# A spectral convolution on one core: unit matrix folded into the weight, output tiles in slots of their own

## The chip, the core and the metric

The kernel runs on one core of one Trainium2 chip. TensorE (PE in the rows) does matrix products from SBUF into the eight PSUM banks; its weight loads (PEld) overlap its products. VectorE (DVE) and ScalarE (ACT) can read PSUM, GpSimd (POOL) here copies inside SBUF, and SyncE (SP) issues all the transfers of data, which sixteen DMA engines carry out. The metric is the device time of one execution in microseconds (us).

## The reference, cut to what matters

```python
# x: (16, 256, 256, 64), kernel_real/imag: (20, 20, 64, 64), w_lin: (64, 64)
fft = jnp.fft.rfftn(points, axes=(1, 2))
modes = fft[:, idx1, :20, :]                       # 20 rows of modes, 20 columns
modes = jnp.einsum('xyij,bxyj->bxyi', kernel, modes)
spec = zeros.at[:, idx1, :20, :].set(modes)
ifft = jnp.fft.irfftn(spec, s=(H, W), axes=(1, 2))
return ifft + points @ w_lin.T + points
```

The output is the sum of three terms: the filtered image, a 64x64 linear map of every pixel, and the pixel itself. All is float32. The input is 268 MB and so is the output.

## The kernel before, in words

The program has three stages, and x is read twice.

**Forward stage** (to about 640 us). `forward` on SP streams all of x through the eight slots of `ring` (each slot is one tile: 128 rows h, 32 columns w, 64 channels, 1 MB). TensorE multiplies with small Fourier matrices and keeps only the low modes, which end in `held`.

**Middle stage** (to about 770 us). The modes are mixed with the kernel weights and put into `spec`. The weight `w_lin` is transposed by TensorE (`w_turned`), and ScalarE copies it into `w_two` (L592 to L595).

**Inverse stage** (from about 770 us to the end). There are 16 images of 16 tiles, so 256 tiles. For each tile TensorE runs one pass of `quarter` (L519): it transposes the tile in four groups of four 128x128 blocks (`turn_x` 0 to 3, L478, into banks 0 to 3), computes the last inverse Fourier step (`inverse_h`, L500) into banks 4 to 7 with start=True, prepares the next rows (`inverse_w`, L486, into banks 0 and 1), and then adds the linear map onto the same banks 4 to 7 in two halves (`linear(0)` onto banks 4 and 5, `linear(1)` onto banks 6 and 7, L514). ScalarE copies each transposed group from its bank into `xt` (`take_x`, L606). VectorE takes the result of `inverse_w` out of banks 0 and 1 (`take_group`, L691), and then makes four additions (`add_x`, L697): each reads one of the banks 4 to 7 and the tile x in `ring`, and writes the sum over x in the same slot. GpSimd prepares `copies` and `rows_now`.

Each engine has a program of its own, in a fixed order, and semaphores join them. Those around the change are:

- `added` counts VectorE's additions. TensorE waits at L526, ahead of `turn_x` 3 and `inverse_h`, until all four additions of the tile before are done, since `inverse_h` overwrites banks 4 to 7. SP waits for the four additions of a tile before it stores the tile (L261).
- `stored` counts the finished stores of a slot. Slots 4 to 7 hold both x and the output. SP issues the store of tile j, waits for the store of tile j-1, and then issues the load of tile j+3 into the slot of tile j-1 (L261 to L270).
- `xt_done` counts TensorE's groups of transposes, `xt_in` ScalarE's copies of them. TensorE waits at L531 for all four copies of the tile, ahead of `inverse_w`.
- `unit_done` counts `linear(0)` and `linear(1)`.

Slots 0 to 3 of `ring` hold the buffers of the middle stage and stand empty in the inverse stage.

Of the kernel before, what the change touches and what calls it, by code (L numbers as in the profile page):

```python
# [28 lines left out]
F32 = mybir.dt.float32  # L29
ALU = mybir.AluOpType  # L30

P = 128
H = W = 256
C = 64
# [33 lines left out]
def spectral_conv(nc, x, k_re, k_im, w_lin, t_h, t_w, t_id, t_iw, t_ih, out):  # L68
    NB = x.shape[0]
    BH = NB // 2  # L70
    with ExitStack() as ctx:  # L71
# [46 lines left out]
        credit = sb("credit", [P, 4], F32)  # L118
# [35 lines left out]
        added = sem("added")  # L154
        stored = [sem(f"stored{s}") for s in range(SLOTS_3)]

        def slot(s):
            return ring[:, s * TILE:(s + 1) * TILE]

# [40 lines left out]
        def _(sp):  # L200
# [58 lines left out]
            def inverse(b, first, last):  # L259
                for j in range(TILES):  # L260
                    sp.wait_ge(added, b * UNITS + 4 * (j + 1) + 1)  # L261
                    sp.dma_start(x_tile(out, b, j), slot(SLOTS - SLOTS_3 + j % SLOTS_3)).then_inc(
                        stored[j % SLOTS_3], 16)
                    if (first and j == 0) or (last and j + SLOTS_3 - 1 >= TILES):
                        continue
                    before = (j - 1) % SLOTS_3
                    n = TILES // SLOTS_3 * b + (j - 1) // SLOTS_3 + 1
                    sp.wait_ge(stored[before], 16 * n)
                    j2 = j + SLOTS_3 - 1
                    load_again(b if j2 < TILES else b + 1, j2 % TILES)  # L270

            inverse(0, True, False)
            with sp.Fori(1, NB - 1) as b:
                inverse(b, False, False)
            inverse(NB - 1, False, True)
            for s in range(SLOTS_3):
                sp.wait_ge(stored[s], 16 * TILES // SLOTS_3 * NB)
# [3 lines left out]
        def _(pool):  # L281
            pool.memset(w_nat[:], 0.0).then_inc(w_zeroed, 1)
            pool.memset(copies[:], 0.0)
            pool.memset(credit[:, 0:1], 0.0).then_inc(now_used, 3)
            pool.wait_ge(h_done, NB * (TILES // 2))
# [61 lines left out]
        def _(pe):  # L347
# [171 lines left out]
            def quarter(Q):  # L519

                for t in range(4):
# [4 lines left out]
                    pe.wait_ge(added, 4 * (4 * Q + t) + 1)  # L526
# [3 lines left out]
                    inverse_h(t)  # L530
# [15 lines left out]
        def _(act):  # L546
# [45 lines left out]
            act.wait_ge(w_turned, 1)  # L592
            for e in range(2):
                last = act.copy(w_two[e * C:(e + 1) * C, :], bank[7][e * C:(e + 1) * C, e * C:(e + 1) * C])
# [163 lines left out]
```

## Time and profile before

| | us |
|---|---|
| median of 3 runs | 2293.05 (2292.6 to 2303.97) |
| the profiled execution, its own time | 2296.01 |
| span of the profiled execution | 2294.2 |
| forward stage, DMA busy throughout | to about 640 |
| inverse stage | about 770 to 2294 |
| TensorE busy over the span | 86% |
| VectorE, ScalarE, GpSimd busy | 37%, 34%, 10% |

The profiled execution is 3 us above the median. The inverse stage is two thirds of the time, and its pattern repeats with every tile. The share of DMA is the mean busy share of the 16 DMA engines; in a short window it can read above 1. Shares over the whole span mix the three stages, so the inverse stage is read by itself below.

### The profile page before, as it was taken

What the parts mean: (1) busy time and instruction counts of PE and PEld (TensorE: products, weight loads), DVE (VectorE), ACT (ScalarE), POOL (GpSimd) and SP (SyncE); (2) the same over time, 40 slices, a digit from 0 to 9 for tenths busy, and PEclk for the clock granted to TensorE, in tenths of its full rate; (3) what the DMA queues carried; (4) which work ended last, traced back from release to release, by engine and by line L of the source; (5) the groups of instructions that cost most, each with busy time, mean ns of one, the idle gap of its engine ahead of it and who ended that gap; (6) DMA issues with size and microseconds to landing.
All of it is one profiled execution on the core that took longest, in us unless ns stands there. A gap on an engine that the chain in (4) does not pass through costs nothing. (4 is left out here: it accounts for less than half of the span.)

```text
span 2294.2 us, 126070 instructions
## 1 busy us (share of the span) xinstructions
PE 1984.4 (86%) x56797; PEld 1385.0 (60%) x56797; DVE 847.3 (37%) x1454; ACT 778.2 (34%) x1311; POOL 222.3 (10%) x669
## 2 busy tenths in 40 slices
PE   5767676767789799999999999999999999999998
PEld 1333243333368577777777777777777777777776
DVE  0001010101023344544544454455445444544454
ACT  2323232323323133333333333333333333333333
POOL 0000000000011211111111111111111111111100
PEclk8989898998989799999999999999999999999999
DMA  9999999999967399999999999999999999999998
GB/s 399 421 422 422 422 422 422 422 422 422 422 174 186 114 344 356 356 354 359 355 355 355 358 356 354 358 355 353 356 360 354 355 356 358 355 354 357 357 355 314
DMA packets 163313, 819.56 MB, mean 357 GB/s; under 512 B 64493, under 2 KB 64853, under 8 KB 64981
## 3 DMA queue, kind: packets, MB, share of 16 engines
q1 hardware_dynamic: 163285, 819.16, 95.4%
q8 instruction: 21, 0.34, 0.1%
q14 instruction: 7, 0.06, 0.0%
HBM read 550.67 MB, written 268.44 MB: 357 GB/s over the span
## 5 line engine op out<-in xcount | busy, mean ns | idle before, releaser
L606 ACT COPY xt<-banks 128x512 f32<-128x512 f32 x1024 | 550.7, 592 | 982.2 <-PE banks L478 972.8
L697 DVE TENSOR_TENSOR ring<-banks,ring 128x512 f32<-128x512 f32 x1024 | 636.3, 684 | 87.0 <-PE banks L514 79.4
L478 PE MATMUL banks<-ident,ring 128*128 128x128 f32 x4096 | 561.1, 280 | 82.3 <-DVE ring L697 73.0
L514 PE MATMUL banks<-w_two,xt 64*64 64x64 f32 x32768 | 537.5, 220 | 6.4 <-issue 6.4
L478 PEld LDWEIGHTS banks<-ident,ring 128*128 128x128 f32 x4096 | 441.1, 141 | 163.1 <-issue 144.2
L514 PEld LDWEIGHTS banks<-w_two,xt 64*64 64x64 f32 x32768 | 502.0, 135 | 32.5 <-issue 6.8
L375 PE MATMUL banks<-ring,dft_h 128*32 128x512 f32 x2048 | 291.4, 704 | 185.7 <-DMA ring<-in_x 152.3
L691 DVE COPY held<-banks 117x256 f32 (+1 forms) x272 | 115.5, 424 | 697.7 <-PE banks L486 697.7
L375 PEld LDWEIGHTS banks<-ring,dft_h 128*32 128x32 f32 x2048 | 64.1, 120 | 382.1 <-issue 293.9
L500 PE MATMUL banks<-rows_now,inv_h 21*64 21x512 f32 x4096 | 286.1, 615 | 0.0
L556 ACT COPY spec<-banks 128x512 f32<-128x512 f32 x128 | 132.8, 1038 | 346.4 <-PE banks L375 346.4
L312 POOL COPY copies<-spec 40x42 f32 (+1 forms) x512 | 128.3, 251 | 1055.5 <-PE banks L486 1000.1
L171 DVE COPY spec<-banks 128x336 f32<-128x336 f32 x64 | 47.6, 744 | 442.7 <-PE banks L391 437.8
L486 PEld LDWEIGHTS banks<-inv_w,copies 40*21 40x21 f32 x8704 | 77.6, 98 | 216.5 <-issue 210.4
L486 PE MATMUL banks<-inv_w,copies 40*21 40x64 f32 x8704 | 125.3, 225 | 3.8 <-POOL copies L312 2.2
L321 POOL COPY rows_now<-held 117x512 f32<-117x512 f32 x128 | 78.0, 609 | 258.7 <-DVE held L691 179.0
L410 PEld LDWEIGHTS banks<-dft_w,spec 128*64 128x64 f32 x2688 | 93.9, 137 | 12.7 <-issue 12.7
L410 PE MATMUL banks<-dft_w,spec 128*64 128x80 f32 x2688 | 96.5, 233 | 0.0
L391 PEld LDWEIGHTS banks<-ident,spec 128*128 128x128 f32 x512 | 62.9, 153 | 40.2 <-ACT spec L556 40.2
L500 PEld LDWEIGHTS banks<-rows_now,inv_h 21*64 21x64 f32 x4096 | 59.8, 130 | 43.3 <-issue 43.3
L391 PE MATMUL banks<-ident,spec 128*128 128x128 f32 x512 | 66.7, 294 | 18.1 <-ACT spec L556 18.1
L192 DVE COPY held<-banks 128x200 f32 (+1 forms) x32 | 13.8, 508 | 152.8 <-PE banks L410 152.8
(35 smaller groups left out, 324.7 us busy)
## 6 DMA issues: line engine op xcount, KB each, us to landing
ring<-in_x SPq DMA_DIRECT2D x512, 1024.0 KB, 8.2
out_y<-ring SPq DMA_DIRECT2D x256, 1024.0 KB, 4.8
ring<-in_k_re SPq DMA_DIRECT2D x20, 320.0 KB, 3.5
ring<-in_k_im SPq DMA_DIRECT2D x20, 320.0 KB, 4.2
dft_w<-in_t_w SPq DMA_DIRECT2D x1, 320.0 KB, 18.5
inv_h<-in_t_ih SPq DMA_DIRECT2D x1, 128.0 KB
inv_w<-in_t_iw SPq DMA_DIRECT2D x1, 104.0 KB
ident<-in_t_id SPq DMA_DIRECT2D x1, 64.0 KB, 18.3
```

Of the source, the lines that this page charges most:

```text
L312: pool.tensor_copy(dst, src).then_inc(copies_in, 1)
L375: last = pe.matmul(bank[t % 2][32 * g:32 * g + 32, :], dft_h[:, hh, :], tile[:, :, 16 * g:16 * g + 16], start=hh == 0, stop=hh == 1, tile_ ...
L391: last = pe.transpose(bank[2 + j % 4][:, P * q:P * (q + 1)], hrow[:, c16 * W + wh * P:c16 * W + (wh + 1) * P], ident[:])
L410: last = pe.matmul(bank[6 + k // 6][half * C:(half + 1) * C, at:at + 2 * MODES], hcol[:, (wh * ROWS + m) * C:(wh * ROWS + m + 1) * C], dft ...
L478: last = pe.transpose(bank[half][:, P * q:P * (q + 1)], ring[:, at:at + P], ident[:])
L486: last = pe.matmul(bank[first_bank + r][CLASS * g:CLASS * g + ROWS, cc * WCLASS:(cc + 1) * WCLASS], copies[HALF * r:HALF * r + MODES, v % ...
L500: last = pe.matmul(bank[4 + g][half * C:(half + 1) * C, :], inv_h[rows, hh, half * C:(half + 1) * C], rows_now[rows, par, :], start=True, ...
L514: last = pe.matmul(o, xt[rows, 2 * s + q // 4, at:at + C], w_two[rows, :], start=False, stop=q == UW - 1, skip_group_check=True, tile_posi ...
L556: act.copy(sub(hrow, t * TILE_W, [[1, TILE_W], [W, 16]]), bank[t % 2][:].rearrange("p (w c) -> p w c", c=16)).then_inc(h_evac, 1)
L606: act.copy(xt[:, half, :], bank[half][:]).then_inc(xt_in, 1)
L691: dve.tensor_copy(dst, src).then_inc(b_in, 1)
L697: dve.tensor_tensor(x_unit, sub(bank[4 + 2 * s + r][:], 0, [[1, UW], [UW, C]]), x_unit, ALU.add).then_inc(added, 1)
```

## The change

In the middle stage VectorE now makes `w_two` as the sum of the transposed weight and the unit matrix (`ident`), so that the product in `linear` already holds the pixel itself. ScalarE's two copies there are gone; ScalarE only gives one first credit on a semaphore.

In the inverse stage the output no longer goes over x. The four additions become four plain copies from banks 4 to 7 into slots 0 to 3 of `ring`: VectorE makes those of banks 4, 5 and 6 (`take_out`), ScalarE that of bank 7, after its four `take_x`. `added` is split into `out_dve` and `out_act`. Both engines first wait that the earlier store from that output slot is done (`stored`, with a first credit given by GpSimd).

SP loads tile j+4 into the slot of tile j as soon as the tile is transposed (`xt_done`), then waits for the output copies of tile j and stores it. No load waits for a store any more.

TensorE waits in another place: ahead of `turn_x` 3 only for VectorE's first two copies of the tile before (banks 4 and 5), and in the middle of `inverse_h`, ahead of bank 6, for VectorE's third and ScalarE's one. The wait for `xt` is split too: ahead of `inverse_w` and `linear(0)` for two copies, ahead of `linear(1)` for all four.

```diff
+        def put_out(copy, Q, t, s, r):
+            dst = sub(ring[:], t * TILE + s * 2 * UNIT + r * C, [[2 * C, UW], [1, C]])
+            return copy(dst, sub(bank[4 + 2 * s + r][:], 0, [[1, UW], [UW, C]]))
...
-            def inverse(b, first, last):
+            def inverse(b, last):
                 for j in range(TILES):
-                    sp.wait_ge(added, b * UNITS + 4 * (j + 1) + 1)
-                    sp.dma_start(x_tile(out, b, j), slot(SLOTS - SLOTS_3 + j % SLOTS_3)).then_inc(
-                        stored[j % SLOTS_3], 16)
...
-                    sp.wait_ge(stored[before], 16 * n)
-                    j2 = j + SLOTS_3 - 1
-                    load_again(b if j2 < TILES else b + 1, j2 % TILES)
+                    if not (last and j + SLOTS_3 >= TILES):
+                        sp.wait_ge(xt_done, 4 * (b * TILES + j + 1))
+                        sp.nop(nofuse=True)
+                        j2 = j + SLOTS_3
+                        load_again(b if j2 < TILES else b + 1, j2 % TILES)
+                    sp.wait_ge(out_act, b * TILES + j + 2)
+                    sp.nop(nofuse=True)
+                    sp.wait_ge(out_dve, 3 * (b * TILES + j + 1) + 2)
+                    sp.nop(nofuse=True)
+                    sp.dma_start(x_tile(out, b, j), slot(j % SLOTS_3)).then_inc(stored[j % SLOTS_3], 16)
...
-            def inverse_h(t):
+            def inverse_h(Q, t):
...
                 for g in range(4):
+                    if g == 2:
+                        pe.wait_ge(out_dve, 3 * (4 * Q + t) + 2)
+                        pe.nop(nofuse=True)
+                        pe.wait_ge(out_act, 4 * Q + t + 1)
+                        pe.nop(nofuse=True)
...
-                    pe.wait_ge(added, 4 * (4 * Q + t) + 1)
+                    pe.wait_ge(out_dve, 3 * (4 * Q + t) + 1)
...
-                    pe.wait_ge(xt_in, 4 * (4 * Q + t) + 4)
+                    pe.wait_ge(xt_in, 4 * (4 * Q + t) + 2)
                     pe.nop(nofuse=True)
                     inverse_w(t, 0)
                     linear(0)
+                    pe.wait_ge(xt_in, 4 * (4 * Q + t) + 4)
+                    pe.nop(nofuse=True)
                     linear(1)
...
-            for e in range(2):
-                last = act.copy(w_two[e * C:(e + 1) * C, :], bank[7][e * C:(e + 1) * C, e * C:(e + 1) * C])
-            last.then_inc(w_ready, 1)
+            act.copy(credit[:, 1:2], ident[:, 0:1]).then_inc(out_act, 1)
...
+                    act.wait_ge(stored[t], 16 * Q + 16)
+                    act.wait_ge(unit_done, 2 * (4 * Q + t) + 2)
+                    put_out(act.copy, Q, t, 1, 1).then_inc(out_act, 1)
...
+            for e in range(2):
+                half = slice(e * C, (e + 1) * C)
+                last = dve.tensor_tensor(w_two[half, :], bank[7][half, half], ident[half, half], ALU.add)
+            last.then_inc(w_ready, 1)
...
-                dve.tensor_tensor(x_unit, sub(bank[4 + 2 * s + r][:], 0, [[1, UW], [UW, C]]), x_unit,
-                                  ALU.add).then_inc(added, 1)
+                put_out(dve.tensor_copy, Q, t, s, r).then_inc(out_dve, 1)
...
-                    for s in range(2):
-                        for r in range(2):
-                            add_x(Q, t, s, r)
+                    dve.wait_ge(stored[t], 16 * Q + 16)
+                    for s, r in ((0, 0), (0, 1), (1, 0)):
+                        take_out(Q, t, s, r)
```

The order of one tile on TensorE in the inverse loop, before (the second of the four tiles of a pass; L478 are the transposes, L500 `inverse_h`, L486 `inverse_w`, L514 both halves of `linear`):

```order
L478 MATMUL banks<-ident,ring 128x128 [waits b_in,x_in5]
L478 MATMUL banks<-ident,ring 128x128 x11
L526 ISA
L528 ISA [waits now_in,added]
L478 MATMUL banks<-ident,ring 128x128 [waits copies_in]
L478 MATMUL banks<-ident,ring 128x128 x3
L500 MATMUL banks<-rows_now,inv_h 64x512 x8
L531 REGISTER_ALU
L486 MATMUL banks<-inv_w,copies 21x64 [waits xt_in]
L486 MATMUL banks<-inv_w,copies 21x64 x15
L514 MATMUL banks<-w_two,xt 64x64 x64
```

And the same tile after the change (the lines are now L485, L512, L493 and L526):

```order
L485 MATMUL banks<-ident,ring 128x128 x11
L538 ISA
L540 ISA [waits now_in,out_dve]
L485 MATMUL banks<-ident,ring 128x128 [waits copies_in]
L485 MATMUL banks<-ident,ring 128x128 x3
L512 MATMUL banks<-rows_now,inv_h 64x512 x4
L506 REGISTER_ALU
L508 REGISTER_ALU [waits out_dve]
L512 MATMUL banks<-rows_now,inv_h 64x512 [waits out_act]
L512 MATMUL banks<-rows_now,inv_h 64x512 x3
...
L526 MATMUL banks<-w_two,xt 64x64 x32
L547 REGISTER_ALU
L526 MATMUL banks<-w_two,xt 64x64 [waits xt_in]
```

The work is the same, product for product; only the places and the counts of the waits differ.

The order of two tiles on SP in the inverse loop, before (`stored0` and `stored1` belong to the slot that is loaded):

```order
L262 DMA out_y<-ring 128x2048 [waits added]
L268 ISA
L206 ISA [waits stored0]
L206 DMA ring<-in_x 128x2048
L261 REGISTER_ALU
L262 DMA out_y<-ring 128x2048 [waits added]
L206 ISA [waits stored1]
L206 DMA ring<-in_x 128x2048
```

And after:

```order
L212 ISA [waits xt_done]
L212 DMA ring<-in_x 128x2048
L272 REGISTER_ALU
L274 ISA [waits out_act]
L276 DMA out_y<-ring 128x2048 [waits out_dve]
L268 REGISTER_ALU
L212 ISA [waits xt_done]
L212 DMA ring<-in_x 128x2048
```

Before, a load followed each store at once, behind a wait for an earlier store; now the load of tile j+4 waits for the transposes of tile j alone and stands ahead of the store of tile j.

## Rows read from the trace of the kernel before

**Rows 1.** The page's parts 1 and 2, in part (40 equal slices).

```profile
PE 1984.4 (86%) x56797; PEld 1385.0 (60%) x56797; DVE 847.3 (37%) x1454; ACT 778.2 (34%) x1311; POOL 222.3 (10%) x669
...
PE   5767676767789799999999999999999999999998
...
DMA  9999999999967399999999999999999999999998
GB/s 399 421 422 422 422 422 422 422 422 422 422 174 186 114 344 356 356 354 359 355 355 355 358 356 354 358 355 353 356 360 354 355 356 358 355 354 357 357 355 314
```

**Rows 2.** Busy time by window: of the forward stage, then of the inverse stage.

```profile
core 0: us, PE busy (x) PEld busy (x) DVE busy (x) ACT busy (x) POOL busy (x), PEclk, DMA share, GB/s
100.00:600.00 500.00, 348.30 (x4140) 171.48 (x4140) 46.77 (x74) 152.67 (x174) 0.00 (x0) 0.90 1.01 422
...
1100.00:2200.00 1100.00, 1040.01 (x35890) 779.26 (x35875) 542.57 (x933) 400.25 (x745) 149.05 (x462) 1.00 0.98 356
```

**Rows 3.** Waits from 1100 to 2200 us: waiter, releaser, total us, times, longest.

```profile
ACT xt L606 <- PE banks L478: 690.1, 326, 3.6
DVE held L691 <- PE banks L486: 500.2, 187, 2.9
...
PE banks L478 <- DVE ring L697: 53.5, 185, 0.4
```

**Rows 4.** Timeline of one tile: start, duration, engine, line, what, idle before.

```profile
1503.26 2.48 DVE L697 TENSOR_TENSOR ring<-banks,ring 128x512 f32<-128x512 f32 x4 [0.38 <-PE banks L514]
...
1504.06 1.53 PE L478 MATMUL banks<-ident,ring 128*128 128x128 f32 x12
...
1505.77 0.34 SPq L262 DMA_DIRECT2D out_y<-ring  x1
...
1505.88 0.65 PE L478 MATMUL banks<-ident,ring 128*128 128x128 f32 x4 [0.29 <-DVE ring L697]
1506.30 0.35 SPq L206 DMA_DIRECT2D ring<-in_x  x1
...
1506.46 1.11 PE L500 MATMUL banks<-rows_now,inv_h 21*64 21x512 f32 x16
...
1507.51 0.45 PE L486 MATMUL banks<-inv_w,copies 40*21 40x64 f32 x32
...
1507.88 2.10 PE L514 MATMUL banks<-w_two,xt 64*64 64x64 f32 x128
...
1509.11 2.49 DVE L697 TENSOR_TENSOR ring<-banks,ring 128x512 f32<-128x512 f32 x4 [0.38 <-PE banks L514]
```

**Rows 5.** Groups by line and shape: count, busy us, mean ns, idle before.

```profile
L697 DVE TENSOR_TENSOR ring<-banks,ring 128x512 f32<-128x512 f32 x1024 | 636.3, 684 | 87.0 <-PE banks L514 79.4
L606 ACT COPY xt<-banks 128x512 f32<-128x512 f32 x1024 | 550.7, 592 | 982.2 <-PE banks L478 972.8
L556 ACT COPY spec<-banks 128x512 f32<-128x512 f32 x128 | 132.8, 1038 | 346.4 <-PE banks L375 346.4
L691 DVE COPY held<-banks 117x256 f32 x256 | 108.7, 424 | 689.9 <-PE banks L486 689.9
L177 DVE COPY ring<-banks 128x512 f32<-128x512 f32 x20 | 13.9, 693 | 28.9 <-PE banks L360 28.9
L594 ACT COPY w_two<-banks 64x64 f32<-64x64 f32 x2 | 0.4, 206 | 0.4 <-PE banks L423 0.4
```

**Rows 6.** Transfers from 1100 to 2200 us: issues, KB each, median us to landing.

```profile
out_y<-ring SPq DMA_DIRECT2D x186, 1024.0 KB, 4.8
ring<-in_x SPq DMA_DIRECT2D x186, 1024.0 KB, 6.8
```

**Rows 7.** A store and a load on idle DMA engines: issues, windows, slow stretch; last, a store alone.

```profile
796.16 0.33 SPq L262 DMA_DIRECT2D out_y<-ring  x1
796.54 0.45 SPq L206 DMA_DIRECT2D ring<-in_x  x1
...
796.50:803.25 6.75, 6.60 (x190) 4.70 (x190) 2.03 (x4) 1.75 (x3) 1.11 (x3) 0.76 0.87 313
...
798.75:800.50 1.75, 1.75 (x52) 0.38 (x40) 0.00 (x0) 0.28 (x1) 0.00 (x0) 0.73 0.88 229
800.50:802.75 2.25, 2.10 (x129) 1.97 (x130) 1.53 (x3) 0.00 (x0) 1.11 (x3) 1.00 0.99 411
2290.50:2293.50 3.00, 0.00 (x0) 0.00 (x0) 0.00 (x0) 0.00 (x0) 0.00 (x0) 0.64 0.85 350
```

More of the change, by code:

```diff
@@ L117, in spectral_conv @@
         rows_now = sb("rows_now", [P, 2, UNIT], F32)
-        credit = sb("credit", [P, 4], F32)
+        credit = sb("credit", [P, 8], F32)
         dft_h_in = sem("dft_h_in")
@@ L153, in spectral_conv @@
         unit_done = sem("unit_done")
-        added = sem("added")
+        out_dve = sem("out_dve")
+        out_act = sem("out_act")
         stored = [sem(f"stored{s}") for s in range(SLOTS_3)]
@@ L257, in _ @@
                 load_again(0, j)
-            def inverse(b, first, last):
+            def inverse(b, last):
                 for j in range(TILES):
-                    sp.wait_ge(added, b * UNITS + 4 * (j + 1) + 1)
-                    sp.dma_start(x_tile(out, b, j), slot(SLOTS - SLOTS_3 + j % SLOTS_3)).then_inc(
-                        stored[j % SLOTS_3], 16)
[L264 to L267, printed above, removed]
-                    sp.wait_ge(stored[before], 16 * n)
-                    j2 = j + SLOTS_3 - 1
-                    load_again(b if j2 < TILES else b + 1, j2 % TILES)
[L272 to L275, printed above, removed]
+                    if not (last and j + SLOTS_3 >= TILES):
[8 more added lines that the diff above has]
+                    sp.dma_start(x_tile(out, b, j), slot(j % SLOTS_3)).then_inc(stored[j % SLOTS_3], 16)
+            with sp.Fori(0, NB - 1) as b:
+                inverse(b, False)
+            inverse(NB - 1, True)
             for s in range(SLOTS_3):
-                sp.wait_ge(stored[s], 16 * TILES // SLOTS_3 * NB)
+                sp.wait_ge(stored[s], 16 * TILES // SLOTS_3 * NB + 16)
         @block.gpsimd
@@ L284, in _ @@
             pool.memset(credit[:, 0:1], 0.0).then_inc(now_used, 3)
+            for s in range(SLOTS_3):
+                pool.memset(credit[:, 3 + s:4 + s], 0.0).then_inc(stored[s], 16)
             pool.wait_ge(h_done, NB * (TILES // 2))
@@ L529, in quarter @@
                     turn_x(Q, t, 3)
-                    inverse_h(t)
-                    pe.wait_ge(xt_in, 4 * (4 * Q + t) + 4)
+                    inverse_h(Q, t)
+                    pe.wait_ge(xt_in, 4 * (4 * Q + t) + 2)
                     pe.nop(nofuse=True)
@@ L674, in step @@
                 take_spread(k)
-            dve.memset(credit[:, 2:3], 0.0).then_inc(added, 1)
+            dve.memset(credit[:, 2:3], 0.0).then_inc(out_dve, 2)
+            dve.wait_ge(w_turned, 1)
+            for e in range(2):
+                half = slice(e * C, (e + 1) * C)
+                last = dve.tensor_tensor(w_two[half, :], bank[7][half, half], ident[half, half], ALU.add)
+            last.then_inc(w_ready, 1)
             combine(0)
@@ L691, in take_group, with take_out @@
                 dve.tensor_copy(dst, src).then_inc(b_in, 1)
-            def add_x(Q, t, s, r):
-                at = (SLOTS - SLOTS_3 + t) * TILE + s * 2 * UNIT + r * C
-                x_unit = sub(ring[:], at, [[2 * C, UW], [1, C]])
+            def take_out(Q, t, s, r):
                 dve.wait_ge(unit_done, 2 * (4 * Q + t) + s + 1)
-                dve.tensor_tensor(x_unit, sub(bank[4 + 2 * s + r][:], 0, [[1, UW], [UW, C]]), x_unit,
-                                  ALU.add).then_inc(added, 1)
+                put_out(dve.tensor_copy, Q, t, s, r).then_inc(out_dve, 1)
             for n in range(GROUPS):
```

1 line of the change is left out of this document (removed).

## Prediction, made before the changed kernel was run

> **What bounds the kernel now.** I read the page's slices first [rows 1]. DMA is at 9 tenths nearly everywhere, but at two rates: 422 GB/s while x is only read, about 356 GB/s once the output is written too. TensorE is at 9 tenths only in that second part. So the inverse stage, 256 tiles and some 1500 us, is where the edit acts and where two resources are near their limit at once.
>
> The windows give the sizes [rows 2]. From 1100 to 2200 us TensorE starts 35890 products. A tile has 192 of them as the rows count them (16 transposes, 16 of `inverse_h`, 32 of `inverse_w`, 128 of `linear` [rows 4]), so this is 186.9 tiles, one every **5.885 us**. TensorE is busy for 1040.0/186.9 = **5.564 us** of it, and the clock is granted in full. DMA stands at 0.98 there.
>
> Then the waits [rows 3]. TensorE's only wait of weight in this stretch is L478 for VectorE's L697: 53.5 us in 185 waits, **0.29 us a tile**. It never waits for a load. ScalarE and VectorE wait for TensorE for hundreds of us and have room. The timeline shows the circle that sets the pace [rows 4]: VectorE's four additions start at 1503.26 and last 2.48 us; the last group of transposes starts 0.14 us after their end, at 1505.88; then `inverse_h` 1.11, `inverse_w` and the first half of `linear` follow without a gap, and the next additions start at 1509.11. The circle is 5.85 us long and TensorE's own work fits inside it with 0.29 us to spare. The additions are on the path, not because VectorE is busy but because all four have to end before banks 4 to 7 may be written.
>
> **The change, part by part.**
>
> *The wait on the additions.* The new first wait asks for two copies instead of four additions. They follow `linear(0)`; `linear(1)` (about 1.05, half of the 2.10 in [rows 4]) and twelve transposes (1.53) lie between on TensorE, 2.58 us, against 0.38 + two copies. A VectorE copy of 512 from a bank took 693 ns (L177), the addition 684 [rows 5], so I take 0.69 and no gain from the plain copy: 0.38 + 1.38 = 1.76 us, over 0.8 us early. The wait goes. Ahead of bank 6 the third VectorE copy is done about 0.7 us after the end of `linear(1)` (it queues behind the first two), and TensorE gets there 1.53 + 0.65 + 0.55 = 2.7 us after it. So that wait costs nothing either, as long as a copy stays under some 2 us.
>
> *ScalarE's new copy.* No row shows a ScalarE copy with this pattern (a bank read with a step, 64-element runs written). The nearest are `take_x`, 592 ns, straight, and L556 at 1038 ns, which scatters single elements [rows 5]. I take 0.6 since the writes here are runs, as those of L697 are, on which VectorE loses nothing; the bounds are 0.59 and 1.04. Behind it on ScalarE stand the four `take_x` of the next tile. Counted from the end of `linear(1)`: at worst 0.1 + 1.04 + 4 x 0.59 = 3.5 us. TensorE wants two of them for `inverse_w` at 1.53 + 0.65 + 1.11 = 3.3 us (two are there at 2.3) and all four for `linear(1)` at 3.3 + 0.45 + 1.05 = 4.8 us. Covered by 1 us or more, so the cost is zero; the cover ends if the copy took over 2 us. ScalarE's sum per tile, 3.0 to 3.4 us, is far below 5.5.
>
> *VectorE's sum* falls from four operations to three: 0.42 + 3 x 0.69 = 2.5 us a tile.
>
> *Added waits on TensorE.* Three more waits a tile, with their fillers. The present wait with a filler ahead of `inverse_w` shows no gap: L500 runs from 1506.46 for 1.11 and L486 starts at 1507.51 [rows 4]. I count 0 to 0.1 us together and take 0.03. **TensorE's new floor** is 5.885 - 0.29 + 0.03 = **5.63 us** (5.56 to 5.70).
>
> *The transfers.* The load of tile j+4 now waits only for the transposes of tile j, which end about 2.2 us after `linear(1)` of the tile before, and is wanted over three tiles later; it lands 6.8 us after its issue [rows 6]. Output slots come free as late as four tiles after; a store lands in 4.8 us. Neither is late, so no wait on x or on `stored` appears by latency. What can limit is the capacity. Per tile the DMA engines are busy 0.98 x 5.885 = 5.77 us, and where DMA surely is the limit, in the forward stage, the same share reads 1.01 [rows 2]. If a tile needs the same engine time as now, the floor is 5.77/1.01 = **5.71 us**. A second reading: at 796.16 and 796.54 a store and a load met idle DMA engines [rows 7]; their window gives 0.87 x 6.75 = 5.87, over 1.01 is 5.81 us. That one holds the start and the end of a burst, so it is the upper bound, and I take 5.71. At the rate of pure reads 2.10 MB would need only 4.97 us; the rest is lost in one slow stretch, 1.75 us at 229 GB/s between the store and the load [rows 7], and it stays, since stores and loads still alternate.
>
> *SP.* Load and store change places, and SP waits in order for `xt_done`, `out_act`, `out_dve`. The store of tile j is ready at most 1.2 us after its last product, the next `xt_done` comes at 2.2 us: neither holds up the other.
>
> *Middle stage and ends.* Two ScalarE copies of 206 ns [rows 5] become two VectorE additions of 64x64, ahead of its first `combine`; 0.1 to 0.5 us at most, taken as nothing. The end gains some 1 us: four additions (2.49) after `linear(0)` become one 0.7 us copy after `linear(1)`.
>
> *Sum.* The later of 5.63 and 5.71 is 5.71. 256 x (5.885 - 5.71) = 45 us. On the profiled execution's 2296 that gives 2251, on the median of 2293, 3 us lower, **2248 us**. The additions leave the path, and what is late next is DMA, with TensorE only 0.08 us behind.
>
> *A rule on the bandwidth.* Pure reads here run at 422 GB/s, the mixture at 356 [rows 2]. The Trainium skill (HBM Reference, Specifications (TRN2)) states an effective 358 GB/s per core, and about 425 for a core that streams alone. The 425 agrees with the reads; the mixture sits oddly close to 358, and were that its ceiling the sum would be 2.097/0.358 = 5.86 us a tile, an estimate from that page, instead of 5.71. I treat the ceiling as a rival below.
>
> **The rivals.**
>
> *A: DMA gives way and TensorE sets the pace.* If the slow stretch gets shorter when store and load are issued 1.0 to 1.5 us apart instead of 0.5 (1505.77 and 1506.30 [rows 4]), the tile takes 5.63: 256 x 0.255 = 65 us, **2228 us**; with free waits 5.56, 2211 at the best. For it: store alone needs only 0.85 x 3.00 = 2.55 us [rows 7]. Against it: in a full queue the spacing of the issues no longer sets which packets meet.
>
> *B: the mixture is already at its ceiling.* DMA at 0.98 may be all that a mixture reaches, the 1.01 belonging to reads alone. Then the tile stays between 5.86 and 5.885: **2287 to 2293 us**, no difference. VectorE's wait would turn into waits for x (L485 for the load) and for `stored`. For it: 0.98 and 356 GB/s in every slice [rows 1]. Against: TensorE today never waits for a load, which a full DMA would sooner or later force, and the circle of 5.85 us explains the pace without DMA.
>
> *C: slower, by longer mixing.* Today every store starts after a pause of the DMA engines and the sixteen of them set out together. With loads and stores queued four deep none pauses, they drift apart, and some read x while others write the output for a longer time. Moving at 229 in place of 420 GB/s costs 0.45 us for each us of it. Up to 5.885 - 5.71 = 0.175, that is 0.39 us of longer mixing, it only eats the gain: this is the point from which it decides. With a stretch of 2.5 instead of 1.75 us the tile takes 5.71 + 0.34 = 6.05: 256 x 0.165 = +42 us, **2335 us**. For it: the stretch exists. Against: it is tied to the change from store to load, of which there is still one a tile.
>
> *D: the waits don't go.* ScalarE's copy or the mid wait could be later than I work out, above 2 us a copy. Nothing in the rows comes near. It would leave 2293.
>
> **How the numbers follow.** My forecast (5.71 to 5.81 us a tile, 2247 to 2274) gets 0.41, A 0.19, B 0.20, C 0.17, D 0.03. A measurement of this kernel tells 0.5% from no change, which is 11.5 us: faster means below 2281.6, slower above 2304.5. Faster is forecast and A, 0.60; same is B and D with a small end of C, 0.24; slower 0.16. The range runs from A's 2215 through B to 2303; what is left out is C beyond its mild end and A's best. Within the forecast itself the range is 2240 to 2274.
>
> **What would show it.** In the profile after: no wait of TensorE for VectorE's output copies (below 0.03 us a tile instead of 0.29), VectorE copies near 0.69 and the ScalarE one near 0.6 us; windows of the inverse stage at 1.00 to 1.01 DMA and 367 GB/s, with short waits of TensorE for x. A shows TensorE busy at 98% or more and DMA below 1. B shows 356 GB/s still, with waits for loads or for `stored`. C shows less than 350 GB/s at full share. I would be wrong above all in the engine time of a store and a load in a full queue, which no row of this trace shows.

## The result and the profile after

The changed kernel takes **2173.19 us** (median of 4 runs, 2166.59 to 2174.5) against 2295.82 us for the kernel before (4 runs). The ratio is 0.9455, with a 95% interval of 0.9422 to 0.9488: faster by 5.4%, or 120 us counted from the median of 2293 that the prediction used. I had forecast 2248, a gain of 45 us, with a range of 2215 to 2303. The sign was right, but my gain was less than half of the measured one, and the result lies below the range.

The page after, the lines that answer to [rows 1], and the chain by engine:

```profile
PE 1932.2 (89%) x56797; PEld 1395.2 (64%) x56797; DVE 694.8 (32%) x1200; ACT 898.6 (41%) x1566; POOL 223.5 (10%) x673
...
GB/s 397 421 422 422 422 422 422 422 422 422 422 364 111 186 181 384 387 388 390 386 387 388 388 389 388 388 390 389 387 390 388 389 389 387 388 388 387 389 387 317
...
PE 78%; DMA 17%; issue 2%; ACT 1%; SPq 1%; POOL 0%; DVE 0%; ACTq 0%; DVEq 0%; POOLq 0%
```

The chain that ended last runs through TensorE for 78% of the span; its 17% of DMA are loads. The forward stage is what it was. In the inverse stage 356 GB/s have become 388. The busy times by window, after, in the columns of [rows 2]:

```profile
1100.00:2000.00 900.00, 894.20 (x32052) 699.96 (x32049) 384.97 (x667) 436.04 (x833) 134.97 (x417) 1.00 1.00 388
```

32052 products of 192 a tile are 166.9 tiles, one every **5.39 us** instead of 5.885. 256 x 0.494 = 126 us, so the inverse stage holds all of the gain (121.5 us between the two profiled executions). TensorE is busy for 99.4% of the time. The waits from 1000 to 2100 us, those of VectorE, ScalarE and TensorE that bear on the change (waiter, releaser, total us, times, longest), against [rows 3]:

```profile
DVE held L710 <- PE banks L493: 563.5, 203, 3.1
ACT ring L164 <- PE banks L526: 557.8, 204, 2.8
...
DVE ring L164 <- PE banks L526: 57.7, 153, 0.4
...
PE banks L485 <- issue: 2.4, 15, 0.2
```

Everyone waits for TensorE, and TensorE for nobody: not for the output copies, not for x, not for a free bank. The timeline of one tile after (it answers to [rows 4]):

```profile
1503.29 1.97 PE L485 MATMUL banks<-ident,ring 128*128 128x128 f32 x16
1503.42 0.59 ACT L164 COPY ring<-banks 128x512 f32<-128x512 f32 x1 [2.73 <-PE banks L526]
1503.98 2.05 ACT L617 COPY xt<-banks 128x512 f32<-128x512 f32 x4
1504.52 0.35 SPq L276 DMA_DIRECT2D out_y<-ring  x1
...
1505.18 1.11 PE L512 MATMUL banks<-rows_now,inv_h 21*64 21x512 f32 x16
1505.48 0.34 SPq L212 DMA_DIRECT2D ring<-in_x  x1
...
1507.83 1.89 DVE L164 COPY ring<-banks 128x512 f32<-128x512 f32 x3 [0.38 <-PE banks L526]
...
1508.63 1.97 PE L485 MATMUL banks<-ident,ring 128*128 128x128 f32 x16
```

The sixteen transposes run as one block of **1.97 us**. Before they were twelve in 1.53 us, a stop of 0.29 us, and four in 0.65 us: 2.18 us of busy rows for the same sixteen products. This 0.21 us is in no wait row, and it is the first thing that my sum left out. By group (busy us and mean ns behind the bar, then the idle time before the group), the kernel before and then the one after, 1100 to 2000 us:

```profile
L478 PE MATMUL banks<-ident,ring 128*128 128x128 f32 x2438 | 332.2, 279 | 49.1 <-DVE ring L697 43.9
L478 PEld LDWEIGHTS banks<-ident,ring 128*128 128x128 f32 x2439 | 260.8, 140 | 97.3 <-issue 85.7 <-POOL copies L312 3.8
L486 PEld LDWEIGHTS banks<-inv_w,copies 40*21 40x21 f32 x4896 | 42.1, 96 | 124.2 <-issue 124.2
```

```profile
L485 PE MATMUL banks<-ident,ring 128*128 128x128 f32 x2660 | 327.0, 276 | 5.8 <-issue 1.8
L485 PEld LDWEIGHTS banks<-ident,ring 128*128 128x128 f32 x2657 | 287.2, 140 | 19.8 <-issue 11.3
L493 PEld LDWEIGHTS banks<-inv_w,copies 40*21 40x21 f32 x5344 | 46.0, 96 | 135.5 <-issue 135.5
L164 DVE COPY ring<-banks 128x512 f32<-128x512 f32 x500 | 314.5, 685 | 52.1 <-PE banks L526 47.1
L164 ACT COPY ring<-banks 128x512 f32<-128x512 f32 x166 | 97.4, 587 | 453.9 <-PE banks L526 453.9
```

Read the weight loads. Before, they sat idle for 97.3/152.9 = 0.64 us a tile ahead of the transposes; after, 19.8/166.9 = 0.12. The difference of 0.52 us accounts for the whole gain a tile (0.494), while the row of the products showed an idle of only 0.32 us. The information stood in the trace of the kernel before, in a row that I did not use; in the timeline of [rows 4] it is this one, beside an idle of 0.29 us in the row of the products:

```profile
1505.87 0.42 PEld L478 LDWEIGHTS banks<-ident,ring 128*128 128x128 f32 x4 [0.53 <-issue]
```

Not every idle of the weight loads is a loss. Those of `inverse_w` (L486, then L493) sat idle for 0.81 us a tile in both kernels, and it cost nothing: the long products of `inverse_h` ran meanwhile, and TensorE's own row has no gap there.

### The profile page after: what moved, and what is told of

It is laid out like the page before. It is cut to its first block, busy times and chain, and to the rows that moved or that the text cites. A ratio compares the mean times of both kernels' runs of the same rounds, so it can differ in the third digit from the quotient of the medians.

```text
span 2172.7 us, 129253 instructions
## 1 busy us (share of the span) xinstructions
PE 1932.2 (89%) x56797; PEld 1395.2 (64%) x56797; DVE 694.8 (32%) x1200; ACT 898.6 (41%) x1566; POOL 223.5 (10%) x673
## 4 chain that ended last, share of the span: by engine, by line
PE 78%; DMA 17%; issue 2%; ACT 1%; SPq 1%; POOL 0%; DVE 0%; ACTq 0%; DVEq 0%; POOLq 0%
PE banks L526 24%; PE banks L485 23%; DMA ring<-in_x 17%; PE banks L512 12%; PE banks L382 6%; PE banks L493 5%; PE banks L442 3%; PE banks L417 2%; PE banks L398 2%; PE banks L367 1%; SPq L208 1%; PE banks L455 1%; ACT spec L570 0%; ACT held L198 0%; POOL copies L319 0%
## 5 line engine op out<-in xcount | busy, mean ns | idle before, releaser
L526 PE MATMUL banks<-w_two,xt 64*64 64x64 f32 x32768 | 540.2, 220 | 1.2 <-issue 1.2
L617 ACT COPY xt<-banks 128x512 f32<-128x512 f32 x1024 | 526.3, 599 | 30.5 <-PE banks L485 30.5
L526 PEld LDWEIGHTS banks<-w_two,xt 64*64 64x64 f32 x32768 | 504.7, 135 | 27.3 <-issue 1.7
L485 PE MATMUL banks<-ident,ring 128*128 128x128 f32 x4096 | 506.4, 277 | 9.3 <-issue 2.8
L164 DVE COPY ring<-banks 128x512 f32<-128x512 f32 x768 | 483.2, 685 | 82.7 <-PE banks L526 75.0
L485 PEld LDWEIGHTS banks<-ident,ring 128*128 128x128 f32 x4096 | 445.8, 141 | 30.9 <-issue 17.1
L382 PE MATMUL banks<-ring,dft_h 128*32 128x512 f32 x2048 | 286.7, 694 | 193.2 <-DMA ring<-in_x 157.6
L164 ACT COPY ring<-banks 128x512 f32<-128x512 f32 x256 | 150.2, 587 | 707.7 <-PE banks L526 707.7
L512 PE MATMUL banks<-rows_now,inv_h 21*64 21x512 f32 x4096 | 287.2, 614 | 1.6 <-issue 1.6
L493 PEld LDWEIGHTS banks<-inv_w,copies 40*21 40x21 f32 x8704 | 77.6, 98 | 217.5 <-issue 211.6
L493 PE MATMUL banks<-inv_w,copies 40*21 40x64 f32 x8704 | 125.4, 225 | 4.7 <-POOL copies L319 2.2
L512 PEld LDWEIGHTS banks<-rows_now,inv_h 21*64 21x64 f32 x4096 | 59.8, 130 | 45.6 <-issue 45.6
```

Of the source, the lines that this page charges most:

```text
L164: return copy(dst, sub(bank[4 + 2 * s + r][:], 0, [[1, UW], [UW, C]]))
L382: last = pe.matmul(bank[t % 2][32 * g:32 * g + 32, :], dft_h[:, hh, :], tile[:, :, 16 * g:16 * g + 16], start=hh == 0, stop=hh == 1, tile_ ...
L485: last = pe.transpose(bank[half][:, P * q:P * (q + 1)], ring[:, at:at + P], ident[:])
L493: last = pe.matmul(bank[first_bank + r][CLASS * g:CLASS * g + ROWS, cc * WCLASS:(cc + 1) * WCLASS], copies[HALF * r:HALF * r + MODES, v % ...
L512: last = pe.matmul(bank[4 + g][half * C:(half + 1) * C, :], inv_h[rows, hh, half * C:(half + 1) * C], rows_now[rows, par, :], start=True, ...
L526: last = pe.matmul(o, xt[rows, 2 * s + q // 4, at:at + C], w_two[rows, :], start=False, stop=q == UW - 1, skip_group_check=True, tile_posi ...
```

## The experiments

Each ran beside the kernel before on the same chip. "Tile" is 900 us divided by the products started from 1100 to 2000 us, over the products of a tile; "DMA time" is the share of the data queue times the tile.

| kernel | us | ratio (95%) | tile | TensorE busy a tile | DMA time a tile | GB/s |
|---|---|---|---|---|---|---|
| before | 2295.8 | | 5.89 | 5.56 | 5.77 | 356 |
| changed | 2173.2 | 0.9455 (0.9422 to 0.9488) | 5.39 | 5.36 | 5.42 | 388 |
| e1 split wait alone | 2223.5 | 0.9649 (0.9618 to 0.968) | 5.63 | 5.38 | 5.47 | 373 |
| e8 slots and loads alone | 2298.5 | 0.9991 (0.9977 to 1.0006) | 5.90 | 5.58 | 5.67 | 356 |
| e9 changed, VectorE makes all copies | 2175.2 | 0.9456 (0.9426 to 0.9486) | 5.40 | 5.37 | 5.44 | 388 |
| e10 own slots, additions kept | 2172.1 | 0.945 (0.9425 to 0.9476) | 5.40 | 5.37 | 5.44 | 388 |
| e3 changed, no mid wait | 2180.2 | 0.9477 (0.9452 to 0.9501) | 5.43 | 5.40 | 5.44 | 386 |
| e2 changed, load behind store | 2172.8 | 0.9445 (0.9422 to 0.9469) | 5.40 | 5.36 | 5.43 | 388 |
| e4 changed, half of linear | 2158.5 | 0.9384 (0.9362 to 0.9407) | 5.43 | 4.54 | 5.38 | 386 |
| e5 e1 with half of linear | 2192.8 | 0.954 (0.9508 to 0.9571) | 5.52 | 4.61 | 5.35 | 380 |
| e6 e4 in pairs | 2125.5 | 0.9248 (0.922 to 0.9276) | 5.27 | 4.70 | 5.29 | 398 |
| e11 changed, in pairs | 2181.5 | 0.9483 (0.9456 to 0.951) | 5.42 | 5.39 | 5.23 | 386 |

Two more have one time each and no interval: e12 at 2287.23 us and e7 at 3503.92 us.

The data queue's line (packets, MB, share of 16 engines), 1100 to 2000 us, of the changed kernel, e11 and e12; the column "DMA time" comes from this share:

```profile
q1 hardware_dynamic: 48001, 349.48, 100.5%
...
q1 hardware_dynamic: 47652, 347.01, 96.4%
...
q1 hardware_dynamic: 44389, 323.28, 95.5%
```

### e1: the split wait, and nothing else

```diff
                 for g in range(4):
+                    if g == 2:
+                        pe.wait_ge(added, 4 * (4 * Q + t) + 3)
+                        pe.nop(nofuse=True)
...
-            dve.memset(credit[:, 2:3], 0.0).then_inc(added, 1)
+            dve.memset(credit[:, 2:3], 0.0).then_inc(added, 3)
```

This is an edit of the kernel before. With two more credits at the start, the unchanged wait ahead of `turn_x` 3 asks for two additions of the last tile, and the new one in mid `inverse_h` for all four; SP's count is raised by two as well.

> The kernel before, with one part of the change alone: TensorE's wait on the additions is split (two of the four ahead of the last group of transposes, all four ahead of bank 6). Additions, slots, stores and loads stay as before. Theory T (TensorE's stop is everything: 0.29 us of wait and 0.2 us of lost overlap where the sixteen transposes were cut in two): a tile of 5.40 us like the changed kernel, about 2173 us, transposes in 1.97 us, DMA engine time per tile down to about 5.4 us by itself. Rival D (the transfers had to be uncoupled too, the load behind the store costs DMA 5.77 us of engine time per tile): TensorE's wait turns into a wait for x or for DMA, a tile of 5.7 us, about 2250 us.

Measured: 2223.5 us, nearly two thirds of the gain (0.035 of 0.055), between the two. The transposes ran as one block of 1.97 us and DMA time fell to 5.47 us by itself, as theory T had it. But a wait took the place of the old one, as rival D had it, at a smaller price (5.63 a tile where it gave 5.7). The waits of e1 from 1100 to 2000 us, TensorE's and then SP's:

```profile
PE banks L478 <- DMA ring<-in_x: 35.5, 48, 1.3
...
SPq L206 <- DMA out_y<-ring: 102.1, 157, 1.7
```

TensorE waits for x, 0.22 us a tile, and SP holds each load back until the store of the tile before has landed, 0.64 us a tile. So both parts of the change bear on it.

### e8, e9, e10: which parts carry it

In e8 the unit matrix, the slots, the uncoupled loads and the split wait for `xt` stay, VectorE makes all four copies, and TensorE waits for all four where it did before:

```diff
-                    if g == 2:
-                        pe.wait_ge(out_dve, 3 * (4 * Q + t) + 2)
-                        pe.nop(nofuse=True)
-                        pe.wait_ge(out_act, 4 * Q + t + 1)
-                        pe.nop(nofuse=True)
...
-                    pe.wait_ge(out_dve, 3 * (4 * Q + t) + 1)
+                    pe.wait_ge(out_dve, 4 * (4 * Q + t) + 3)
...
-                    put_out(act.copy, Q, t, 1, 1).then_inc(out_act, 1)
...
-                    for s, r in ((0, 0), (0, 1), (1, 0)):
+                    for s, r in ((0, 0), (0, 1), (1, 0), (1, 1)):
```

> The changed kernel with the other half of the change alone: unit matrix in the weight, output slots of their own, loads uncoupled from stores, but VectorE makes all four copies and TensorE waits for all four ahead of the last group of transposes, as before. Theory T2 (two limits: TensorE's circle through VectorE, and the transfers chained to each other; both had to go): the circle is 5.85 us as before, so 2290 to 2300 us, no gain, TensorE's 0.29 us of wait is back. DMA engine time per tile: about 5.77 us if it belongs to a queue that runs empty every tile, about 5.45 us if the slots of their own made it cheaper.

Measured: no gain at all, 0.9991. TensorE's rows show the old stop again (idle of 48.9 and 97.4 us, where the kernel before had 49.1 and 97.3), with VectorE's copies in place of the additions:

```profile
L483 PE MATMUL banks<-ident,ring 128*128 128x128 f32 x2448 | 333.5, 279 | 48.9 <-DVE ring L164 43.8
L483 PEld LDWEIGHTS banks<-ident,ring 128*128 128x128 f32 x2448 | 261.7, 140 | 97.4 <-issue 85.8 <-POOL copies L317 3.8
```

DMA time a tile is 5.67 us, between the two values that I had named. The split wait for `xt` is in e8 too, so it brings nothing by itself; and e1, which lacks it, shows no wait of TensorE for ScalarE.

e9 is e8 with the wait split again (two copies ahead of `turn_x` 3, four ahead of bank 6):

> The changed kernel with VectorE making all four output copies (ScalarE none) and the split wait kept. The last copy is done 1.9 us after the end of linear(1), TensorE wants bank 6 after 2.5 us. Theory T2: no wait, same as the changed kernel, 2173 us within 0.5%. If ScalarE's share carries gain: slower, a wait for VectorE in the middle of inverse_h.

Measured: 2175.2 us, the full gain. e8 and e9 differ only in TensorE's wait. That one edit takes 0.50 us off the tile: 0.29 of wait and 0.21 of busy time (5.58 to 5.37). ScalarE's copy isn't needed.

e10 then drops the unit matrix too and keeps the four additions, with the sum written into a slot of its own:

```diff
-                last = dve.tensor_tensor(w_two[half, :], bank[7][half, half], ident[half, half], ALU.add)
+                last = dve.tensor_copy(w_two[half, :], bank[7][half, half])
...
-                put_out(dve.tensor_copy, Q, t, s, r).then_inc(out_dve, 1)
+                at = s * 2 * UNIT + r * C
+                dst, x_unit = (sub(ring[:], n * TILE + at, [[2 * C, UW], [1, C]]) for n in (t, SLOTS - SLOTS_3 + t))
+                dve.tensor_tensor(dst, sub(bank[4 + 2 * s + r][:], 0, [[1, UW], [UW, C]]), x_unit,
+                                  ALU.add).then_inc(out_dve, 1)
```

SP issues the load of tile j+4 right behind the store of tile j.

> Split wait and slots of their own, but no unit matrix and no ScalarE copy: VectorE makes four additions as before, reading x from its slot and writing the sum into the output slot; the load of tile j+4 follows the store of tile j and needs no earlier store. If only the place of the wait and the room for the transfers matter: 5.40 us a tile, 2173 us, the same as the changed kernel (the load is issued 1.9 us after linear(1) of its tile and wanted 14 us later, landing takes 9). If the freeing of x at the transposes (which needs the unit matrix) matters: waits for x and 2190 to 2225 us.

Measured: 2172.1 us, the full gain. The unit matrix in the weight and ScalarE's share bring nothing here; what is needed is the place of TensorE's wait, and output slots of their own, so that no load has to wait for a store.

### e3 and e2: details that could have mattered

e3 takes the waits out of `inverse_h`, as e8 does, and asks for all copies ahead of `turn_x` 3:

```diff
-                    pe.wait_ge(out_dve, 3 * (4 * Q + t) + 1)
+                    pe.wait_ge(out_act, 4 * Q + t + 1)
+                    pe.nop(nofuse=True)
+                    pe.wait_ge(out_dve, 3 * (4 * Q + t) + 2)
+                    pe.nop(nofuse=True)
```

> The changed kernel with all of TensorE's waits for the output copies ahead of the last group of transposes, none in the middle of inverse_h. Both theories: the four copies are done 1.0 us after the end of linear(1) at the latest and TensorE arrives there after 1.4 us, so 2173 us, within 0.5%, and the sixteen transposes still last 1.97 us together. If instead the mid wait carries the gain: up to 0.5 us a tile, towards 2290 us.

Measured: 2180.2 us; the intervals of the ratios overlap. With ScalarE taking the fourth copy, all four are done before TensorE comes to `turn_x` 3, and the mid wait is not needed. Beside e9 this means that one of two ways is enough: ScalarE's share, or the mid wait.

e2 moves these lines of SP behind the store of tile j:

```diff
-                    if not (last and j + SLOTS_3 >= TILES):
-                        sp.wait_ge(xt_done, 4 * (b * TILES + j + 1))
-                        sp.nop(nofuse=True)
-                        j2 = j + SLOTS_3
-                        load_again(b if j2 < TILES else b + 1, j2 % TILES)
...
                     sp.dma_start(x_tile(out, b, j), slot(j % SLOTS_3)).then_inc(stored[j % SLOTS_3], 16)
+                    if not (last and j + SLOTS_3 >= TILES):
+                        sp.wait_ge(xt_done, 4 * (b * TILES + j + 1))
+                        sp.nop(nofuse=True)
+                        j2 = j + SLOTS_3
+                        load_again(b if j2 < TILES else b + 1, j2 % TILES)
```

> The changed kernel with one edit in SP: the load of tile j+4 is issued right behind the store of tile j, as before the change, instead of ahead of it at the end of the transposes. Theory T: no difference, 2173 us, within 0.5%, no wait of TensorE for x. Rival D (the spacing of store and load is what took DMA's engine time per tile from 5.77 to 5.42 us): back towards 5.7 us a tile, 2250 us, with DMA at 1.0 and less than 370 GB/s.

Measured: 2172.8 us, no difference. The edit moves the load less than it was meant to: in the timelines from 1300 to 1900 us it is issued 0.97 us after the store in the changed kernel (median), 0.67 in e2 and 0.53 in the kernel before. e10 has the old spacing in full, 0.54 us (a store at 1503.00, the load at 1503.53), and still 5.44 us of DMA time a tile, like the changed kernel; e8 has 0.87 us and 5.67. So the spacing of store and load isn't what changed DMA's time per tile; the reason that rival A of the prediction gave for its DMA part was wrong.

### e4, e6, e11: where DMA's limit lies

e4 halves the rows of `linear` (every second of the eight blocks is left out), so that TensorE has room:

```diff
-                for q in range(2 * UNIT // P):
+                for q in range(0, 2 * UNIT // P, 2):
```

> The changed kernel without every second block of the linear map (64 of the 128 rows of linear per tile are left out), so that TensorE's work per tile falls from 5.37 to 4.32 us and DMA becomes the limit: it measures the floor of the transfers in the new arrangement. Theory T with an elastic DMA: the tile takes 5.0 to 5.2 us, near the 4.97 us of pure reads. Rival D (DMA is the limit already, its 1.00 says so): it stays at 5.3 to 5.4 us, 2150 to 2173 us, with waits of TensorE for x.

Measured: 2158.5 us and 5.43 us a tile on average, with waits of TensorE for x (144.9 us in the window): close to rival D's 5.3 to 5.4 us. So over most of the stage the changed kernel, at 5.39 us, runs level with what DMA gave here. But the average hides a faster stretch. The windows of e4 at 900 to 1060 us and at 1400 to 1600 us:

```profile
900.00:1060.00 160.00, 141.54 (x4084) 102.78 (x4082) 69.22 (x126) 82.94 (x158) 25.77 (x80) 1.00 1.01 427
1400.00:1600.00 200.00, 169.83 (x4588) 126.76 (x4583) 79.37 (x144) 94.86 (x176) 29.02 (x90) 0.94 0.97 374
```

For 160 us the same mixture of loads and stores moved at 427 GB/s, about as fast as pure reads (422). From 1000 us on, in steps of 200 us, it was 405, 393, 374, 387 and 386. The queue was full in both windows shown: stores landed 16.7 us after issue in the first and 18.3 in the second. What separates them I can't say from these traces.

e6 is e4 with loads and stores issued two by two:

```diff
-                for j in range(TILES):
+                for j in range(0, TILES, 2):
...
+                        for j2 in (j + SLOTS_3, j + SLOTS_3 + 1):
+                            load_again(b if j2 < TILES else b + 1, j2 % TILES)
...
+                    for j1 in (j, j + 1):
+                        sp.dma_start(x_tile(out, b, j1), slot(j1 % SLOTS_3)).then_inc(stored[j1 % SLOTS_3], 16)
```

> The kernel e4 (half of the rows of linear left out, DMA the limit at 5.43 us a tile, 386 GB/s) with loads and stores issued two by two: loads of tiles j+4 and j+5, then stores of j and j+1. Theory S (DMA's time over the 4.97 us of pure reads is lost at each change from store to load in the queue, 0.46 us): half as many changes, so 5.2 us a tile, about 2105 us, 403 GB/s. Rival M (a mixture of reads and writes simply runs at 386 GB/s however it is ordered): 5.43 us, 2158 us, no difference from e4.

Measured: 2125.5 us, 5.27 us a tile at 398 GB/s. The floor moves with the order, by 0.16 us where theory S gave 0.23. So the order of issue has a price. That it is the change from store to load that costs is theory S's reading of it, and even then it is not the whole of what a mixture loses. e6 also showed new waits for stores to land (ScalarE 222.0 us in all), so 5.27 is not a pure DMA floor.

e11 puts the pairs into the complete changed kernel:

> The changed kernel, complete, with loads and stores issued two by two as in e6. TensorE works 5.37 us of a 5.40 us tile, so a DMA floor of 5.27 instead of 5.43 us can give nothing: 2173 us within 0.5%. If DMA is what holds the changed kernel at 5.40: down to 5.37, 2165 us.

Measured: 2181.5 us, no gain (0.4% above, intervals overlapping), although DMA time a tile fell from 5.42 to 5.23 us. TensorE holds the changed kernel; by e4 DMA is just beneath it. No complete kernel here beat the changed one by more than its scatter.

### e5: what held e1

> The kernel e1 (before, with the split wait alone) with half of the rows of linear left out, so that TensorE's work falls from 5.37 to 4.3 us a tile. Theory K (e1 is held by a circle of transfers over three tiles: store issued, landed after 6.5, load issued, landed after 8.3, tile turned, multiplied and stored, 16.7 us for three tiles = 5.57): the time barely falls, 5.3 to 5.6 us a tile, 2150 to 2215 us, with waits of TensorE for x of about 1 us a tile, at clearly less than the 386 GB/s or at landings of 7 us or more. Rival P (TensorE is still what holds e1): a tile under 5.0 us, below 2080 us.

(e5 is e1 with the same cut of `linear` as e4.) Measured: 2192.8 us, 5.52 us a tile, as theory K has it. Taking 0.77 us of busy time from TensorE gave back only 0.10 us; the rest turned into waits for x:

```profile
PE banks L478 <- DMA ring<-in_x: 147.9, 146, 2.3
```

That is 0.91 us a tile. The landings of e1, from 1100 to 2000 us, make the circle (median us to landing at the end of the line):

```profile
out_y<-ring SPq DMA_DIRECT2D x160, 1024.0 KB, 6.5
ring<-in_x SPq DMA_DIRECT2D x160, 1024.0 KB, 8.3
```

A slot shared by x and output has to be stored and filled again between the end of a tile's `linear` and the transposes of the tile four later. The store is issued 1.8 us after `linear` ends (timeline), lands 6.5 us later, and the load behind it lands after another 8.3: 16.6 us. TensorE passes in three tiles and its own wait, 3 x 5.63 + 0.22 = 17.1 us, so the circle is tight within 3%. In e5 the same two sums are 2.1 to 2.4 + 6.7 + 8.2 = 17.0 to 17.3 and 3 x 5.52 + 0.91 = 17.5 us. In the kernel before, a store had landed after 4.8 us [rows 6], and the load stood behind the next tile's store instead, 6.4 us after its own slot's: 1.6 + 6.4 + 6.8 = 14.8 of 17.7 us, with 2.9 to spare. So the circle became tight because the landings grew as the pace rose from 5.885 to 5.63 us. Pace is not all that they hang on: e8 shows 6.5 and 9.0 us at the pace of the kernel before. The slots of their own take the store's landing out of the circle.

### e12 and e7: DMA time when TensorE is slower

e12 does the first four transposes of each tile twice, e7 all sixteen (the same line without the condition), both in the changed kernel with the same output.

```diff
-                for q in range(4):
+                for q in (0, 1, 2, 3, 0, 1, 2, 3) if half == 0 else range(4):
```

> The changed kernel with the first four transposes of each tile done twice (same output): 0.46 us more of TensorE's work, so its pace goes from 5.40 to about 5.86 us a tile, the pace of the kernel before, without any stop in it and with the transfers of the changed kernel; about 2290 us. It reads DMA's engine time per tile at that pace. If engine time per tile follows the pace (a queue that keeps up with a slower engine meets itself less full and takes longer per packet), it is 5.6 to 5.8 us, share 0.96 to 0.98, as in the kernel before (5.77) and e8 (5.67). If it belongs to the arrangement, it stays at 5.42 us, share 0.925. If the loop has outgrown its instruction store as in e7, the time is above 2600 us with stops of TensorE that no other engine ends, once per four tiles.

Measured: 2287.23 us, 5.84 us a tile without a stop, DMA share 0.955, 5.57 us a tile; stores landed after 4.3 us. That is just under the 5.6 to 5.8 of "follows the pace", and well above "stays at 5.42". The edit touches TensorE's work alone, so the same bytes in the same arrangement took 0.15 us more DMA time when the work came slower. The other 0.20 us up to the 5.77 of the kernel before are not explained by the pace.

> The changed kernel with every one of the sixteen transposes of a tile done twice (same output), so that TensorE's work grows from 5.37 to about 7.2 us a tile and DMA has time to run empty. It measures DMA's engine time per tile at low load. Theory E (engine time per tile is longer when a store and a load meet an empty queue, so 5.77 us before was no demand): 5.6 to 5.9 us of engine time per tile. Rival C (engine time per tile belongs to the arrangement of slots and is constant): 5.42 us, share 0.75. Time about 2640 us.

Measured: 3503.92 us, 860 us more than expected, and 5.52 us of DMA time a tile, between the two theories. A tile took 10.6 us here, so DMA time does not simply go on rising as the pace falls; beyond that e7 decides nothing. The surprise is told below.

## Why the prediction was wrong

**What bounds the kernel before** was read rightly: the circle of TensorE through VectorE. e8 and e9 show it: moving that wait is worth the whole 5.4% once the transfers are free, and freeing the transfers alone is worth nothing. What bounds the changed kernel was not: I said DMA, and it is TensorE.

**"The wait goes"** was right, in both places, and the copies cost what I took: 685 ns on VectorE (0.69 taken), 587 ns on ScalarE (0.6 taken). No wait behind them appeared. One figure on the way was wrong: 0.7 us after the end of `linear(1)` is by my own terms when VectorE's third copy starts (0.38 + 1.38 - 1.05), and 1.4 when it ends. Measured it ended 1.0 us after (1507.83 + 1.89 in the timeline after), and TensorE came to bank 6 at 2.4, so nothing hung on it. The middle stage showed no change worth a term.

**TensorE's new floor, 5.63 us, was the first term mis-sized.** It measured 5.39. I subtracted the wait of 0.29 us from the tile and treated the busy 5.564 us as work that stays. It doesn't: the cut cost another 0.21 us inside the busy rows (1.53 + 0.65 against 1.97). A transpose's row is 0.273 us long (median), but inside a run of twelve in 1.53 us one starts every 0.114, over the end of the one before. A product that starts after a stop has nothing to overlap with, which costs 0.16 us; and the mean length was 279 ns instead of 276, 0.05 us over sixteen. The row of four transposes at 0.65 us, 0.16 each, beside twelve at 0.127 each, stood in [rows 4]. The 0.03 us for added waits did not show. With the overlap the sum would have been 5.885 - 0.29 - 0.21 = 5.39. The Trainium skill (Trainium Kernel Development and Optimization, Performance Expectations) says that matmul busy time is a bad metric for how close a kernel is to roofline (the best that the hardware could give), because matmuls are pipelined, and names the busy share of the weight loads as one of two good ones. The trace agrees: tiles came faster by a factor of 1.092, the busy share of the weight loads rose by 1.098 (70.9 to 77.8%), that of the products only by 1.051 (94.6 to 99.4%).

**DMA's floor, 5.71 us, was the second, and the one that set my number.** In the sum it counted for 20 us over TensorE's floor; TensorE's own error of 0.24 us a tile counted for 61 (my number was 75 too high). I took the engine time of a tile (5.77 us) as a demand that stays. It is not one: it read 5.77, 5.67, 5.57, 5.42 and 5.23 us for the same 2 MB in the kernel before, e8, e12, the changed kernel and e11. e12 changed nothing but TensorE's work and moved it by 0.15, e11 nothing but the order of issue and moved it by 0.19. A share near 1 beside an engine that never waits for data is no proof of a limit. Even so a limit is close: e4 gives 5.43 us averaged over the stage.

**The rivals.** None of their prices could reach 2173 us, since all of them held TensorE to 5.56 us a tile or more. A (DMA gives way, TensorE sets the pace) is what happened, with 0.19 of the chance and a price of 2228 us, since it used the mis-sized floor; my "free waits" figure for it, 2211, also fell short. Its reason, the spacing of store and load, is refuted by e10 (and by e2, as far as it goes). B fell: a mixture ran at 388 GB/s in the changed kernel and at 427 for 160 us in e4, on one core alone. So 358 GB/s is no ceiling of a mixture. The Trainium skill (HBM Reference, Specifications (TRN2)) does not say that it is: it gives 358 as the share of a core while both cores of a domain stream, and about 425 for a core that streams alone, with which the 422 of the reads and the 427 agree. The 356 of the kernel before was its pace, 2.097 MB in 5.885 us. C (longer mixing when the queues are deep) did not slow the changed kernel. Its premise, that before every store starts after a pause of the DMA engines, has no row behind it either: in windows of 0.5 us from 1499.8 to 1512.8 the share stays between 0.65 and 1.30, and at the stores it is 0.85 to 1.05. e4 does show the rate of a deep queue falling from 427 to between 374 and 393 GB/s later on, so the fear had a basis, but even those rates are 96% or more of what the changed kernel asks for. D had no sign of it. The 2240 at the low end of the forecast's own range comes from no term: 5.71 us a tile gives 2248.

## What to carry to other kernels

A stop in the middle of a run of small matrix products cost here the wait and the lost overlap around it: price it from the idle of the weight loads at the stop, as far as it exceeds their idle where nothing stops, and not from the busy time of the products. A buffer that is free early was worth nothing here while the engine waited for the wrong event, and the right event was worth nearly two thirds while buffers were chained through a store's landing. The landing time to use in such a circle is the one of the faster kernel; here it was longer (6.5 and 8.3 us against 4.8 and 6.8). A DMA share near 1 counted the time that packets took here and not a demand, so test a floor by cutting work elsewhere.

## What the runs showed of the hardware that I had not expected

**Instruction loading.** e7 has 64 more products in its loop of four tiles than the changed kernel, e12 has 16. e12 runs as reckoned; e7 stops four times in each of its 21 passes, at no other engine's doing. Its waits, and the line of its instruction queue from 1100 to 2000 us:

```profile
PE banks L485 <- issue: 165.2, 42, 5.2
...
PE banks L526 <- issue: 42.9, 42, 1.5
```

```profile
q8 instruction: 190, 3.11, 1.6%
```

The whole runs of the changed kernel and of e12 load 0.34 MB of instructions each; e7 loads 3.11 MB in 900 us, nine loads of 16 KB in every pass, and stands still for up to 5.2 us at a time, 9.8 us a pass. So between e12 and e7 the loop outgrew what is kept, and the instructions are fetched again in each pass. The stops explain 208 us of the 900; the granted clock in the same window was 0.88 of its full level instead of 1.00, and the transposes took 314 ns instead of 276. How the rest of the 860 us divides up is not shown.

**A full queue at changing rates.** In e4 the same alternation of 1 MB loads and stores ran at 427 GB/s for 160 us and later at 374 to 393, as shown above; no run here tells why.
